# The last three row tiles of attention's contexts: how they are turned and summed, and which engine copies them

## The edit

The copy to `ctx_t` goes from VectorE to ScalarE, where it stands in step 7 of the head's 16 half steps, behind an exponential and, where there is one, a tanh. The turn is made by three transposes against the identity instead of three f32 products with `both_halves`, so each row then holds both halves, 64 columns apart. VectorE adds these in a reduction into `whole_sum`, and takes the reciprocal and the product from there. The constant `both_halves` goes, with its setup.

```diff
@@ ScalarE
+            def move_context(n):
+                act.wait_ge(whole_used, NT * (n + 1))
+                nc.scalar.copy(ctx_t[:, :], values_ps[1][:, 0:HALF - SPLIT]).then_inc(ctx_moved, 1)
...
                         if u == 7 and in_stage(b, h, 2):
                             tanh(i - 1, STEADY[3])
+                        if u == 7 and n > 0:
+                            move_context(n - 1)
@@ VectorE
-            def move_context(n):
-                dve.wait_ge(whole_used, NT * (n + 1))
-                nc.vector.tensor_copy(ctx_t[:, :], values_ps[1][:, 0:HALF - SPLIT]).then_inc(ctx_moved, 1)
...
                 rest = NT - NSPLIT
-                acc = values_ps[1][:, 0:rest * FW].rearrange("p (s c) -> p s c", c=FW)
-                chain_h.link(nc.vector.reciprocal(row_sum_inv[:, 1, 0:rest], acc[:, :, DC]))
-                nc.vector.tensor_tensor(context[par][:, NSPLIT:NT, h * DC:(h + 1) * DC], acc[:, :, 0:DC],
+                halves = values_ps[1][:, 0:rest * P].rearrange("p (s k c) -> p s c k", s=rest, k=2)
+                chain_h.link(nc.vector.tensor_reduce(whole_sum[:, :, :], halves[:, :, 0:W, :], AX.X, ALU.add))
+                chain_h.link(nc.vector.reciprocal(row_sum_inv[:, 1, 0:rest], whole_sum[:, :, DC]))
+                nc.vector.tensor_tensor(context[par][:, NSPLIT:NT, h * DC:(h + 1) * DC], whole_sum[:, :, 0:DC],
...
                     if weights:
                         wquant.scales()
-                    if before:
-                        move_context(n - 1)
@@ TensorE
             def turn_values(n):
                 pe.wait_ge(ctx_moved, n + 1)
                 for k in range(NT - NSPLIT):
-                    last = mm(values_ps[1][:, k * FW:k * FW + W], ctx_t[:, k * P:(k + 1) * P], both_halves[:, :], start=True, stop=True)
+                    last = tr(values_ps[1][:, k * P:(k + 1) * P], ctx_t[:, k * P:(k + 1) * P], ident[:, :])
                 last.then_inc(ctx_turned, 1)
```

More of the change, by code:

```diff
@@ L157, in mla_fp4_ffn_kernel @@
         wdown_raw = sb("wdown_raw", [P, I])
-        both_halves = sb("both_halves", [P, W])
         absorb = sb("absorb", [P, 2, H, W], F32R)
@@ L210, in mla_fp4_ffn_kernel @@
         ctx_sum = sb("ctx_sum", [P, NSPLIT, DC])
+        whole_sum = sb("whole_sum", [P, NT - NSPLIT, W])
         ctx_t = sb("ctx_t", [P, HALF - SPLIT])
@@ L287, in mla_fp4_ffn_kernel @@
         values_used = [sem(f"values_used{i}") for i in range(2)]
-        chain_h = Chain(sem("chain_h"), 2)
+        chain_h = Chain(sem("chain_h"), 3)
         ctx_transposed, ctx_t_ready = sem("ctx_transposed"), sem("ctx_t_ready")
@@ L302, in mla_fp4_ffn_kernel @@
         N_DOWN_W, N_UP_W, N_FFN_W = 10, 10, 5
-        N_CONSTS = 19
+        N_CONSTS = 16
         W_TURNED = 3 * DC + 2
@@ L786, in _ @@
             copy_xq_t(LAST - 1, miscB)
+            move_context(B * H - 1)
             def copy_context_pair(m):
@@ L1144, in batch @@
                         chain_s.mark(wquant.store())
[L1146 to L1150, removed]
             row_statistics(0, 0)
@@ L1203, in _ @@
             store_quantized(LAST - 1, quantize_both)
-            move_context(B * H - 1)
             normalize_whole(B * H - 1, H - 1, 1)
```

## The computation

```python
scores = jnp.einsum('bhsd,bhtd->bhst', q, k) * scale
attn = jax.nn.softmax(scores, axis=-1)
o = jnp.einsum('bhst,bhtd->bhsd', attn, v_c)
x = x + (o.reshape(...) @ W_O + b_O)
x = x + fp4_linear(silu(gate) * up, w_down)      # gate, up: fp4_linear of the normed x
```

## Baseline

| what | value |
|---|---|
| median of 3 runs | 1392.77 us (1392.16 to 1393.31) |
| the profiled execution's own time | 1396.01 us |
| its span in the profile | 1394.2 us |
| busy, TensorE matmul / weight load | 1300.5 us (93%) / 855.5 us (61%) |
| busy, VectorE / ScalarE / GpSimd | 1095.2 (79%) / 1016.0 (73%) / 932.6 us (67%) |
| chain that ended last | PE 70%, DVE 13%, ACT 7%, issue 6% |
| of it `values_ps` L1405 (the turn) | 2% |

### Its profile

The page is one execution under the profiler, slowest core; times in us unless marked ns, Lnnn a source line. Parts: engine busy times, 40 slices in busy tenths (PEclk is TensorE's granted clock), DMA queues, the critical chain, the costliest instruction groups (busy, mean ns, idle before and its releaser), DMA issues.

```text
span 1394.2 us, 32057 instructions
## 1 busy us (share of the span) xinstructions
PE 1300.5 (93%) x10401; PEld 855.5 (61%) x10401; DVE 1095.2 (79%) x2928; ACT 1016.0 (73%) x2145; POOL 932.6 (67%) x1682
## 2 busy tenths in 40 slices
PE   6589999999999999999999999999999999999956
PEld 4345555666666666666666666666666666666544
DVE  3257676888888888888888888888888888888777
ACT  3258777887778877787778877788778877877521
POOL 3047666876777677777777677777777777777800
PEclk9759999999999999999999999999999999999977
DMA  2211011101111021101111021101111021100000
GB/s 77 56 38 44 2 54 45 33 24 48 44 39 38 6 61 50 36 23 48 43 38 40 8 61 51 34 23 44 43 39 31 7 62 50 37 9 9 24 4 16
DMA packets 58542, 50.08 MB, mean 36 GB/s; under 512 B 15509, under 2 KB 42966, under 8 KB 58376
## 3 DMA queue, kind: packets, MB, share of 16 engines
q1 hardware_dynamic: 58376, 48.03, 12.2%
HBM read 10.04 MB, written 4.19 MB: 10 GB/s over the span
## 4 chain that ended last, share of the span: by engine, by line
PE 70%; DVE 13%; ACT 7%; issue 6%; SPq 2%; DMA 1%; POOL 0%; POOLq 0%; ACTq 0%; DVEq 0%
PE scores_ps L1371 15%; PE rowmax_ps L1354 13%; PE values_ps L1399 11%; PE values_ps L1385 4%; PE values_ps L1387 4%; DVE pair_max L919 3%; PE miscA L1442 3%; ACT above L640 2%; PE values_ps L1405 2%; PE miscB L1418 2%; PE miscA L1428 2%; PE miscB L1431 2%; ACT prob L696 2%; DVE wide_q L365 1%; PE miscB L1436 1%
## 5 line engine op out<-in xcount | busy, mean ns | idle before, releaser
L582 POOL TENSOR_TENSOR prob_lo<-prob 128x256 f16<-128x256 f32 x1024 | 616.7, 623 | 371.8 <-ACT above L640 364.4
L696 ACT ACTIVATE prob<-scores_ps 128x512 f32<-128x512 f32 x1024 | 611.3, 600 | 204.7 <-PE scores_ps L1371 203.7
L919 DVE CUSTOM_DVE_ANT_0 pair_max<-rowmax_ps,above 128x512 f32<-128x512 f32 x512 | 353.0, 689 | 191.0 <-ACT above L640 168.0
L1371 PE MATMUL scores_ps<-cq,kk 100*128 100x512 f32 x1024 | 391.3, 457 | 13.8 <-ACT prob L696 11.2
L640 ACT ACTIVATE above<-rowmax_ps 128x512 f32<-128x512 f32 x512 | 303.8, 593 | 20.9 <-PE rowmax_ps L1354 19.5
L584 POOL TENSOR_TENSOR prob_lo<-prob 128x128 f16<-128x128 f32 x512 | 253.4, 495 | 4.5 <-ACT prob L696 4.5
L1371 PEld LDWEIGHTS scores_ps<-cq,kk 100*128 100x128 f32 x1024 | 177.4, 192 | 84.6 <-ACT prob L696 30.7
L1399 PE MATMUL values_ps<-prob,c_full 128*64 128x384 f32 x1024 | 222.8, 514 | 0.0
L1354 PE MATMUL rowmax_ps<-kk,cq 98*128 98x512 f32 x512 | 210.5, 411 | 12.1 <-DVE row_max L919 11.8
L1354 PE MATMUL rowmax_ps<-kk_diff,cq 98*128 98x512 f32 x512 | 207.6, 405 | 8.4 <-DMA kk_diff<-stage_hi 8.2
L1385 PEld LDWEIGHTS values_ps<-cval,prob 128*128 128x128 bf16 x2560 | 174.5, 101 | 30.1 <-issue 19.7
(11 more groups left out here) (237 smaller groups left out, 1778.7 us busy)
## 6 DMA issues: line engine op xcount, KB each, us to landing
kk<-stage_hi SPq DMA_DIRECT2D x128, 66.0 KB
kk<-stage_hi SPq DMA_DIRECT2D x128, 64.0 KB
kk<-stage_lo SPq DMA_DIRECT2D x128, 64.0 KB
kk_diff<-stage_hi SPq DMA_DIRECT2D x64, 66.0 KB
x_in<-in_L_attn_h_t_dram SPq DMA_DIRECT2D x8, 512.0 KB, 4.2
out_dram<-y SPq DMA_DIRECT2D x64, 64.0 KB
x_res<-in_L_attn_h_t_dram SPq DMA_DIRECT2D x56, 64.0 KB, 1.9
cq<-cq SPq DMA_DIRECT2D x8, 392.0 KB
```

Of the source, the lines that this page charges most:

```text
L582: pool.tensor_tensor(prob_lo[:, r, part], prob[:, r, part], prob_hi[:, r, part], ALU.subtract)
L696: nc.scalar.activation(prob[:, u % 2 * NRING + tile % NRING, :], scores_ps[u % 2][:, :], ACT.Exp).then_inc(prob_ready, 1)
L919: nc.vector.tensor_tensor_reduce(out=pair_max[:, :], in0=rowmax_ps[1][:, :], in1=above[:, j % 2, :], scale=1.0, scalar=LOWEST, op0=ALU.add ...
L1371: mm(to[:, :], kk[h][:, t * P:(t + 1) * P], cq[par][h % 2][:, cols(half)], start=True, stop=True)\
```

## Forecast, written ahead of the run

The prediction took TensorE to bound the kernel where the change acts. From 1392.8 us it took 11 for the turn, added 3 for waits on the copy and took 2 for VectorE: about 1383 us, range 1376 to 1392.

## Measured

The edit cost 0.76% of the run time.

| kernel | median | ratio to the kernel before (95% interval) |
|---|---|---|
| before, timed beside it | 1393.04 us (4 runs) | |
| changed | 1402.53 us (1400.97 to 1403.82, 4 runs) | 1.0076 (1.006 to 1.0093) |

The change makes the kernel slower by 0.76%, about 10 us. The profiled execution took 1403.35 us, its span is 1401.6 us (1394.2 before).

A forecast was written before the change was run, and what follows sets the result against it.

The forecast's parts named there:

- What bounds the kernel: Where the change acts, TensorE bounds the kernel: 70% of the chain, in a steady head from matmul group to group without gap.
- The turn by transposes: Turning whole contexts on TensorE: six passes of 0.59 us become three transposes of 0.33 to 0.47, saving 8 to 17, likeliest 11 us.
- The copy on ScalarE: Copy moved behind ScalarE's tanh, estimated 0.5 us: next exponential about 0.3 us later, absorbed; waits at the turn cost some 3 us.
- VectorE, the step that failed: VectorE loses the 0.54 us copy, gains a small reduction; earlier work and about 0.3 us later release offset, leaving 2 us gain.
- The size of the addition: VectorE's added reduction of 198 elements should take about 0.3 us, judged from 0.48 us for 320 elements.
- The way to the other side: TensorE waits 0.25 us or more per head for ScalarE's copy, later release adds 0.05; about 1397 us; slower by over 0.2%: 0.08.

## Review

### Why the prediction was wrong

The forecast was 1383 us, 10 us faster; measured were 1402.53, 10 us slower (ratio 1.0076, 1.006 to 1.0093). In each of a head's eight steps VectorE takes the maximum of a probe product. The main cause: the change raises VectorE's work per head by about 0.6 us in the one stretch, between the probe maxima of steps 4 and 5, where VectorE had 0.45 us of slack. VectorE's busy time there went from 1.89 to 2.50 us, its idle time from 0.45 to 0.08, and the stretch from 2.34 to 2.58 us: from then on VectorE set the pace. With exactly the same work, but the reciprocal and the product done a head later in a stretch with slack, and TensorE waiting only for the reduction, the stretch took 2.15 us and the kernel 0.9945 (0.9922 to 0.9968) of the time before. With TensorE waiting only for the reduction, but all of VectorE's work left in place, the stretch stayed at 2.58 us and the ratio was 1.0094 (1.0074 to 1.0113).

- **What bounds the kernel.** The prediction said TensorE, from a chain that ran without a gap. That held only up to VectorE's small slack: in the kernel before the bank's release ended 0.51 us ahead of TensorE's use of it, on average. The change pulled TensorE 0.27 us forward and pushed the release 0.58 us back. 0.85 against 0.51 leaves a wait of about 0.34 us; the stretch in which it falls grew by 0.41. Nor was the chain TensorE's in every head: in the trace before, in a first head of a batch, where the next batch's statistics add to VectorE's work, it went through VectorE over this very release:

```profile
714.65 0.59 DVE pair_max L919
...
715.25 0.10 DVE row_sum_inv L955
...
715.38 0.04 DVE context L956
...
715.55 0.51 DVE wide L993
716.06 0.26 DVE wide L981
```

- **The turn by transposes.** The gain was right in kind and too small: 11 us expected, within 8 to 17; 0.71 us per head became 0.44, 17 us. The 0.44 lies in the 0.33 to 0.47 us expected for three transposes; it was the six passes that were taken as 0.59 us, and held TensorE for 0.71 up to the next group. The 38 us that the prediction counted for them on the chain were 2.4% of the span, some 33 us, as the chain does not pass through the turn in every head.
- **The copy on ScalarE.** Expected to be absorbed, with some 3 us of waits. The size was about right, the place was not: TensorE waited for the copy four times, 2.5 us in all. What shows in the traces is VectorE's stretch between the maxima of steps 3 and 4: 2.17 us per head in both kernels with the copy on VectorE, 2.24 to 2.26 in the six with it on ScalarE, an estimated 4 to 6 us over 64 heads. Moved alone, the copy gave a ratio of 1.0015 (1.000 to 1.003); with the copy put back on VectorE, the changed kernel was still at 1.0043 (1.0025 to 1.006). So it is the smaller part of the loss.
- **VectorE, the step that failed.** The prediction set the copy's 0.54 us, which VectorE loses, against the reduction's 0.3 us, which it gains, and left 2 us of profit. Busy time in one stretch did not pay for busy time in another. The copy stood between the maxima of steps 2 and 3, whose distance is set elsewhere: it stayed at 2.53 us (2.54 before), and VectorE's idle time there rose from 0.48 to 0.94. The reduction went where the slack was short. The margin that mattered could be read in the trace before: in one head an idle time of 0.52 us before the maximum of step 5, and a bank free 0.6 us ahead of its use.
- **The size of the addition.** Expected 0.3 us; the reduction took 0.36, and the product went from 0.26 to 0.42 us on average (0.44 in most heads), as both of its operands then lay in SBUF while GpSimd was reading SBUF. The FFN's normalization of a row tile, which the change does not touch, stands behind them in the same stretch and went from 0.35 to 0.53 us. With the sum in PSUM the product was back at 0.26 us and the ratio at 1.0023 (1.0006 to 1.0039), so by the two ratios the longer product carried the larger part of the loss.
- **The way to the other side.** The prediction named a wait for ScalarE's copy as the strongest reason for a slower kernel, and priced the later release at only 0.05 us of wait. It was the other way round: TensorE hardly waited for the copy, and VectorE's added work, which also made the release late, carried the loss.

The wait for the bank was how the loss showed, not all of its cause. When TensorE was made to wait only for the reduction, that wait vanished, and the ratio was 1.0094: the weight loads of TensorE's probes then waited for VectorE instead, 68 us in all against 34. Two things act there. VectorE's load between the maxima of steps 4 and 5 is unchanged, and the stretch stays 0.24 us per head longer than in the kernel before; and an FFN division grew from 0.69 to 0.99 us beside GpSimd, which by the traces costs 0.09 us per head after what the next stretches give back, against the 0.30 us by which TensorE came to its use of the bank sooner. So the division alone does not explain why that gain was lost. No run kept the late release with VectorE's work back at its old size; what the release alone would cost stays open.

Of the 17 us that the turn saves, the kernel with the two operations moved keeps about 8 (ratio 0.9945). VectorE's two maxima there came 0.19 us closer, not 0.27, which is 12 of the 17 us; the other 4 are about what the stretch between the maxima of steps 3 and 4 grew by, from 2.17 to 2.25 us, as in every kernel with the copy on ScalarE.

### What to carry to other kernels

Slack is counted by the stretch between two points of synchronization, not by an engine's busy share: work that left a stretch with idle time brought nothing here, and about as much work put into one with too little slack set the pace. Before moving work, read for the place where it lands how far ahead of its user the result is ready, and add up both shifts, the earlier user and the later result. If a release can be signalled by the last read, finish the rest where the engine waits anyway.

### What the runs showed of the hardware

- A VectorE product of 96 columns with one operand in PSUM took 0.258 us (256 to 259 ns in all heads); with both in SBUF, 0.437 us (median) beside a GpSimd subtraction, and 0.259 us (median) when it was moved to another place in the head, where a third of them still took longer. Every lengthened one ended 0.11 to 0.12 us after a GpSimd subtraction, as in one head at 736.56 after 736.44. The Trainium skill, "SBUF — State Buffer", section "Who interferes with whom", says that a DVE instruction with two SBUF inputs contends with a GpSimd instruction that reads SBUF. These traces agree, with 0.437 us against 0.258.
- The normalization of a row tile for the FFN, a VectorE operation on SBUF, also grew, from 348 to 529 ns on average, when the change shifted it against GpSimd: 37 of 51 took over 0.42 us (2 of 53 before), and each of these ended 0.08 us after a GpSimd subtraction. Groups of 280 to 1300 us, the kernel before and then the changed one:

```profile
L981 DVE TENSOR_SCALAR wide<-x,mean_var,rstd 128x128 f32<-128x128 f32 x53 | 18.4, 348 | 0.0
```

```profile
L984 DVE TENSOR_SCALAR wide<-x,mean_var,rstd 128x128 f32<-128x128 f32 x51 | 27.0, 529 | 0.0
```

- Three f32 transposes of 128x128 hold TensorE for 0.44 us up to the next group, three f32 products of the same weights with 33 columns for 0.71 us. The products show six weight loads, the transposes three.
